# A graph-attention layer: another order of work at its head and its end, and edge loads issued by ScalarE

### Which function is being tuned?

```python
q, k, v = ((x @ W).reshape(8, 1354, 256) for W in (Wq, Wk, Wv))
a = einsum('hnd,hmd->hnm', q, k) * 256 ** -0.5 + 2 * adj
a = where(adj == 0, -1e6, a)
a = where(adj == 0, 0, softmax(a))
out = einsum('hnm,hmd->hnd', a, v).transpose(1, 0, 2).reshape(1354, 2048)
y = layernorm(x + out @ Wout)
```

### Which lines change?

At the head: eight value pieces are made before the first scores instead of four, and 12, 16, 4, 2 and 2 behind tiles 0 to 4 instead of 16, 16, 4 and 4 behind tiles 0 to 3. The first three tiles are turned at once instead of one tile later. In tile 4 the first half of V and of the first group are split before the exponential, and VectorE instead of GpSimd makes V's low part. The K load of the second head is issued in tile 5 instead of tile 1.

The 85 loads of edge tiles are issued by ScalarE just before its exponential; SyncE issued them before, after the same wait.

At the end: the last group gets a buffer of its own, `pt_lo_2`, where `turned[0]` lay, so its transfers wait for GpSimd's clearing of it and no longer for the product two groups earlier. The orders of all engines change, and the rows of the last three tiles are projected with the nodes on the partitions, straight into the form in which they are stored.

```diff
-V_FIRST = 0
-V_BEHIND = ((1, 2, 3, 4), (5, 6, 7, 8), (9,), (10,))
 V_PIECES = CG * TILES
+V_AHEAD = 2 * CG
+V_BEHIND = (range(8, 20), range(20, 36), range(36, 40), range(40, 42), range(42, V_PIECES))
+V_SOON = len(V_BEHIND) - 1
...
     pt_lo_t = [pt_lo_0, pt_lo_1]
+
+    def pt_lo_of(g):
+        return pt_lo_2 if g == GROUPS * H - 1 else pt_lo_t[g % 2]
+
     w2 = (wk2, wq2, wv2)
...
-        PAIRS = ((0, 1), (2, 3), (4, 5), (6, 7), (8,), (9,), (10,))
-        PAIR_BANK = (3, 3, 0, 1, 2, 3, 0)
+        LOTS = ((0, 1), (8, 9), (10,), (2, 3), (4, 5), (6, 7))
+        LOT_BANK = (3, 3, 3, 0, 3, 0)
...
-            for b in range(EDGES):
-                sp.wait_ge(e_stored[b], 16 * len(range(b, TILES, EDGES)))
             for i in range(H * TILES):
                 h, t = i // TILES, i % TILES
                 j, s = place(t)
-                if i + EDGES < H * TILES:
-                    b, _ = edge_buf(i + EDGES)
-                    sp.wait_ge(biased, i + 1)
-                    sp.dma_start(edge[b][:, :], escr[(i + EDGES) % TILES, :, :]).then_inc(e_loaded[b], 16)
...
                 if h < H - 1:
-                    if t == 1:
+                    if t == (5 if h == 0 else 1):
...
-                if i == len(V_BEHIND):
+                if i == V_SOON:
...
-                if t in (4, 5) and i != 5:
+                if t in (4, 5) and h > 0:
                     split_v(h, t - 4)
-                if i == 4:
-                    split_v(h, 1)
...
+            pool.wait_ge(q_ready, H * TILES)
+            pool.wait_ge(moved[0], SHUFFLE * (GROUPS * H // 2))
+            pool.wait_ge(moved_last[0], SHUFFLE_LAST * (GROUPS * H // 2))
+            nc.gpsimd.memset(pt_lo_2[3 * SQ:P, TILES - 1, :].bitcast(FP32), 0.0).then_inc(pt_clear, 1)
             shuffle_last(GROUPS * H - 1)
 
...
+            for n in range(3, V_AHEAD):
+                evacuate(n)
 
             act.wait_ge(consts, 3)
+            for b in range(EDGES):
+                act.wait_ge(e_stored[b], 16 * len(range(b, TILES, EDGES)))
 
             def exp(i):
                 b = i % 2
                 act.wait_ge(biased, i + 1)
+                if i + EDGES < H * TILES:
+                    e, _ = edge_buf(i + EDGES)
+                    act.dma_start(edge[e][:, :], escr[(i + EDGES) % TILES, :, :]).then_inc(e_loaded[e], 16)
...
-                if t in (4, 5) and i != 5:
+                if t in (4, 5) and h > 0:
                     values_high(h, t - 4)
-                if i == 4:
-                    values_high(h, 1)
...
+                behind = V_BEHIND[i] if i < len(V_BEHIND) else ()
                 for n in behind[:1]:
                     evacuate(n)
+                if i == END:
+                    high(begun(i) + 1, 0)
+                if i == V_SOON:
+                    for n in behind[1:]:
+                        evacuate(n)
+                    behind = ()
+                    values_high(0, 0)
+                    high(0, 0)
                 exp(i)
+                if i == V_SOON:
+                    values_high(0, 1)
                 for n in behind[1:3]:
                     evacuate(n)
-                if i == END:
-                    normalise(i)
                 if t in (2, TILES - 1) and begun(i) >= 0:
                     product_high(begun(i))
-                if t % 2 == 0 and t >= 2 and begun(i + 1) >= 0:
+                if t % 2 == 0 and t >= 2 and i not in (V_SOON, END) and begun(i + 1) >= 0:
                     high(begun(i + 1), 0)
-                if i < END:
-                    normalise(i)
+                normalise(i)
                 if t in (4, 6, 8) and begun(i) >= 0:
                     product_high(begun(i))
                 for n in behind[3:]:
...
             g = GROUPS * H - 1
             high(g - 1, 1)
             high(g, 0)
+            end_high(0)
+            product_high(g - 1)
             high(g, 1)
-            for n in range(3):
-                end_high(n)
-            product_high(g - 1)
-            deviation(0, TILES - 3)
+            end_high(1)
+            end_high(2)
+            deviation(0, LAST_TILES[0])
             product_high(g)
-            for b in range(3):
-                deviation(TILES - 3 + b, TILES - 2 + b)
+            for t in LAST_TILES:
+                deviation(t, t + 1)
...
-                if 0 < i < END:
+                if V_SOON <= i < END:
                     turn_blocks(i - 1)
+                if i == V_SOON:
+                    values_low(0)
+                    low(0, 0)
+                if i == V_SOON + 1:
+                    values_low(1)
                 if i == END:
+                    low(begun(i) + 1, 0)
                     denominator(i)
                 if t == TILES - 1 and begun(i) >= 0:
                     product_low(begun(i))
                 if i < END:
                     denominator(i)
+                if i < V_SOON - 1:
+                    turn_blocks(i)
                 if (t == 0 or t % 2 == 1 and t >= 3) and begun(i) >= 0:
                     low(begun(i), 1)
                     if begun(i) > 0:
                         add(begun(i) - 1)
                 if t == 2 and begun(i) >= 0:
                     product_low(begun(i))
-                if t % 2 == 0 and t >= 2 and begun(i + 1) >= 0:
+                if t % 2 == 0 and t >= 2 and i not in (V_SOON, END) and begun(i + 1) >= 0:
                     low(begun(i + 1), 0)
...
+            def values_low(half):
+
+                k0, k1 = HALVES[half]
+                dve.wait_ge(v_hi, half + 1)
+                nc.vector.tensor_tensor(v2[1][:, k0:k1, :], vraw[:, k0:k1, :], v2[0][:, k0:k1, :].bitcast(FP32),
+                                        ALU.subtract).then_inc(v_lo, 1)
...
+            def residual(n):
+
+                t0, t1 = LOTS[n][0], LOTS[n][-1] + 1
+                bank, rows = LOT_BANK[n] * BANK, min(P, N - t0 * P)
...
+            def last_residual(b):
+                t = LAST_TILES[b]
+                bank, rows = LAST_BANK[b] * BANK, min(P, N - t * P)
+                dve.wait_ge(y_done, GROUPS * H + b)
+                dve.wait_ge(z_made, len(LOTS) + b)
+                nc.vector.tensor_tensor(z[0:rows, t, :], ps[0:rows, bank:bank + D], z[0:rows, t, :], ALU.add
+                                        ).then_inc(z_made, 1)
...
             g = GROUPS * H - 1
+            residual(0)
             low(g - 1, 1)
             add(g - 2)
-            statistics(0)
+            statistics(LOTS[0], 1)
             low(g, 0)
+            end_low(0)
+            residual(1)
+            product_low(g - 1)
             low(g, 1)
-            for n in range(3):
-                end_low(n)
-            product_low(g - 1)
-            statistics(1)
+            end_low(1)
+            end_low(2)
+            residual(2)
             add(g - 1)
-            statistics(2)
-            statistics(3)
-            finish(0, 0, TILES - 3)
+            for n in (3, 4, 5):
+                residual(n)
+                statistics(LOTS[n], n + 1)
+            finish(0, 0, LAST_TILES[0])
             for b in range(3):
-                block_low(b)
-            block_add(0)
-            block_add(1)
-            statistics(4)
-            block_add(2)
-            statistics(5)
-            finish(1, TILES - 3, TILES - 2)
-            statistics(6)
-            finish(2, TILES - 2, TILES - 1)
-            finish(3, TILES - 1, TILES)
+                last_low(b)
+            for b in range(3):
+                last_residual(b)
+                statistics(LAST_TILES[b:b + 1], len(LOTS) + b + 1)
+            for b in range(3):
+                finish(b + 1, LAST_TILES[b], LAST_TILES[b] + 1)
...
             def rows_back(n):
-                bank = PAIR_BANK[n] * BANK
-                pe.wait_ge(y_added, GROUPS * (H - 1) + n + 1)
...
-                    pe.wait_ge(end_lo, n - 1)
-                for at, t in enumerate(PAIRS[n]):
+                bank = LOT_BANK[n] * BANK
+                pe.wait_ge(y_added, GROUPS * (H - 1) + place(LOTS[n][0])[0] + 1 - (GROUPS if n in (1, 2) else 0))
+                if n in (1, 2):
+                    pe.wait_ge(z_made, n)
+                if n == 3:
+                    pe.wait_ge(end_lo, 1)
+                if n > 3:
...
+            def project_rows(b):
+
+                n0 = b * P
+                n1 = min(n0 + P, COLS[-1])
+                bank = LAST_BANK[b] * BANK
+                pe.wait_ge(o_lo, GROUPS * H + b)
+                pe.wait_ge(y_added, GROUPS * H - 1)
+                for n, (d, (a, p)) in enumerate((d, ab) for d in range(DC) for ab in TERMS):
+                    last = nc.tensor.matmul(ps[0:n1 - n0, bank:bank + D], o2[a][:, d, n0:n1], wo2[p][:, d, :],
+                                            start=n == 0, stop=n == 5)
                 last.then_inc(y_done, 1)
 
             g = GROUPS * H - 1
             rows_back(0)
             project(g - 2)
+            attend(g - 1, 0, HALVES[0][1])
             turn_end()
```

(150 more changed lines are left out.)

### Where does the old version spend its time?

How to read it: one execution, slowest core, us unless ns; L and a number is a source line. 1 busy time by engine, 2 the same in 40 slices (tenths; PEclk the granted TensorE clock), 3 DMA queues, 4 the chain that set the end, 5 groups by cost and what they waited for, 6 DMA issues and landing times.

```text
span 964.4 us, 14740 instructions
## 1 busy us (share of the span) xinstructions
PE 927.1 (96%) x5623; PEld 849.4 (88%) x5623; DVE 629.1 (65%) x831; ACT 517.8 (54%) x595; POOL 420.9 (44%) x554
## 2 busy tenths in 40 slices
PE   6999999996999999999999999999999999999976
PEld 6999988875999999999999999999999999999876
DVE  5633330135686877786777777787878786878664
ACT  3333345435665656655674665566556655675530
POOL 0001010037444844583466366545854584467310
PEclk9999999997999999999999999999999999999977
DMA  8699996767889698979887989779697969867631
GB/s 300 238 382 362 359 361 212 257 181 190 231 192 243 165 262 186 245 162 263 212 213 183 278 177 231 213 201 226 196 249 189 257 147 253 208 171 175 155 52 58
DMA packets 176701, 213.06 MB, mean 221 GB/s; under 512 B 124248, under 2 KB 145350, under 8 KB 174584
## 3 DMA queue, kind: packets, MB, share of 16 engines
q1 hardware_dynamic: 161784, 183.67, 65.1%
q0 software_dynamic: 14848, 28.47, 15.9%
HBM read 110.70 MB, written 42.29 MB: 159 GB/s over the span
## 4 chain that ended last, share of the span: by engine, by line
PE 81%; DVE 7%; ACT 4%; DMA 3%; issue 3%; SPq 1%; POOL 0%; ACTq 0%; DVEq 0%
PE ps L995 32%; PE ps L972 27%; PE ps L938 12%; PE ps L953 5%; PE ps L1008 4%; DVE pt_lo L786 3%; DVE den L764 3%; ACT prob L614 1%; ACT pt_hi L632 1%; DMA qraw<-q_spill 1%; DMA v_spill<-v_out 1%; DMA land<-in_wk 1%; SPq L400 1%; PE ps L1054 1%; ACT o_hi L640 0%
## 5 line engine op out<-in xcount | busy, mean ns | idle before, releaser
L995 PE MATMUL ps<-pt_hi,v_hi 128*128 128x256 f32 (+3 forms) x880 | 256.0, 291 | 11.2 <-DVE pt_lo L786 11.2
L995 PE MATMUL ps<-pt_hi,v_lo 128*128 128x256 f32 (+3 forms) x880 | 254.5, 289 | 0.0
L995 PE MATMUL ps<-pt_lo,v_hi 128*128 128x256 f32 (+3 forms) x880 | 254.3, 289 | 0.0
L536 POOL DMA_DIRECT2D pt_lo<-turned x320 | 197.2, 624 | 96.9 <-PE ps L995 64.6
L614 ACT ACTIVATE prob<-prob,nmin 128x1354 f32<-128x1354 f32 x88 | 125.8, 1429 | 192.5 <-DVE nmin L756 191.4
L972 PE MATMUL ps<-k_hi,q_hi 128*128 128x512 f32 x528 | 195.9, 371 | 3.7 <-DVE nmin L756 2.0
L972 PE MATMUL ps<-k_lo,q_hi 128*128 128x512 f32 x528 | 196.0, 371 | 0.0
L972 PE MATMUL ps<-k_hi,q_lo 128*128 128x512 f32 x528 | 194.7, 369 | 0.0
L995 PEld LDWEIGHTS ps<-pt_hi,v_hi 128*128 128x128 f32 (+1 forms) x880 | 167.4, 190 | 14.3 <-issue 14.3
L494 POOL TENSOR_TENSOR q_hi<-qraw,zeros 128x256 fp32r<-128x256 f32 x88 | 69.1, 785 | 254.1 <-PE ps L972 215.5
L995 PEld LDWEIGHTS ps<-pt_lo,v_hi 128*128 128x128 f32 (+1 forms) x880 | 167.3, 190 | 0.0
(11 more groups left out here) (94 smaller groups left out, 1284.0 us busy)
## 6 DMA issues: line engine op xcount, KB each, us to landing
edge<-e_spill SPq DMA_DIRECT2D x85, 677.0 KB, 6.2
pt_lo<-turned SPq DMA_DIRECT2D x198, 88.0 KB, 4.9
pt_lo<-turned POOLq DMA_DIRECT2D x195, 88.0 KB, 4.3
kraw<-k_spill SPq DMA_DIRECT2D x8, 1354.0 KB, 7.7
qraw<-q_spill SPq DMA_DIRECT2D x8, 1354.0 KB, 12.9
v_spill<-v_out SPq DMA_DIRECT2D x40, 256.0 KB, 2.9
vraw<-v_spill SPq DMA_DIRECT2D x8, 1280.0 KB
e_spill<-edge SPq DMA_DIRECT2D x11, 677.0 KB, 9.4
```

Source lines behind the costliest of these rows:

```text
L536: pool.dma_start(dst[SQ * q:SQ * q + SQ, 0:nb, a * WIDE[j]:a * WIDE[j] + w], src[SQ * a:SQ * a + SQ, q:BLOCKS:4, 0:w]).then_inc(moved_last ...
L995: last = nc.tensor.matmul(o_ps[:, d, 0:c], v2[a][0:rows, k, d * P:(d + 1) * P], p, start=k == 0 and n == 0, stop=k == TILES - 1 and n == 2)
```

### How long did it take before?

| | |
|---|---|
| time, median of 3 runs (lowest to highest) | 966.92 us (966.78 to 967.04) |
| the profiled execution: time, span | 967.26 us, 964.4 us |
| TensorE (PE) busy | 927.1 us (96%) |
| VectorE (DVE) busy | 629.1 us (65%) |
| ScalarE (ACT) busy | 517.8 us (54%) |
| GpSimd (POOL) busy | 420.9 us (44%) |
| TensorE's share of the chain that ended last | 81% |

### What was expected?

TensorE was taken to bound the kernel nearly everywhere, so only the two ends could gain much. The sum was 966.9 - 10.5 (start) - 7 (finish) + 1 (edge loads) = 950.4 us; predicted 950 us, range 944 to 958.

### Did it help?

Slower: a run takes 2.3% more time than it did.

The changed kernel takes 988.61 us (median of 4 runs, 987.33 to 990.89) beside 966.85 us of the kernel before on the same chip: ratio 1.0231, 95% interval 1.0209 to 1.0253. It is 21.8 us slower, outside the predicted range of 944 to 958 us, and slower where faster was predicted.

The account below looks back on a forecast made before the run.

Parts of the forecast that it names:

- What an edge load costs on ScalarE: Before the exponential, 85 loads at about 0.60 us of ScalarE's time each; charged 1 us in all, at head boundaries.
- The middle has slack: Over the long middle, ScalarE waits long for the minimum in most tiles, so the added load issues cost little there.
- The head: At the kernel's start, shorter TensorE waits and less slow clock were to save some 10.5 us.
- The wait of 7.9 us for the split probabilities: TensorE's longest such wait, at the kernel's start; about 6 of the 7.9 us were to go.
- the 2.0 us for the minimum: TensorE's wait at the kernel's start, to go wholly because two value pieces now cover it: 2.0 us.
- 2 to 3 us of slow clock: At the kernel's start, where TensorE's clock is 0.50 in the 5 us from 230 on, 2 to 3 us saved.
- The end: At the kernel's finish, splitting for the previous product first and projecting the last rows directly were to save 7 us.
- the wait of 4.5 us: TensorE's wait near the finish, since the last group's second half is split before the previous product; about 4 us saved.
- the estimate of 3 us for the rest: In the tail, projecting the last rows directly, without turning them back, shortens projections run at clock 0.50: about 3 us.
- The sum for the orders: Savings at both ends of the kernel from the new orders together: 10.5 us at the start and 7 at the finish.
- The strongest way to slower: No slack: 0.60 us per issue delays ScalarE's split in half of 85 tiles, 25 us more, 975 us; chance of slower 0.03.

### Why was the prediction wrong?

The main cause of the 21.8 us: the 85 edge loads moved from SyncE's queue to ScalarE's and cost 41.8 us there, while the new orders gained 20.1 us. With the loads back on SyncE and all orders new (called the orders alone below) the kernel took 946.81 us; with the loads alone moved, in the kernel before, 1008.76 us, which is 41.8 us too (35 to 45 us by its interval).

- **What an edge load costs on ScalarE (1 us forecast, 41.8 us measured) is the step that failed.** It counted ScalarE's time alone, from the 0.60 us that one issue took on SyncE. For that it was about right: ScalarE's issue takes 0.33 us, and with all 85 issues kept but only a sixteenth of their bytes the kernel took 948.03 us, 1.2 us more than with the loads on SyncE. The price, put at nothing, lies in the transfer engines. SyncE issued the edge loads behind the small transfers that turn a group of tiles (the shuffle): in the third head, the shuffle of tiles 6 and 7 was issued from 443.24 to 454.83 us and the next three edge loads from 455.53 us on. ScalarE issued two of them inside the same shuffle (457.19 and 465.89 us, in 451.69 to 473.09 us). Its queue then held 28.6% of the engines' time, and the shuffle took 21.4 us instead of 15.1. The Trainium skill says in DMA: Bandwidth & Descriptors, section Queues, rings and completion order, that each transfer engine goes round between the queues that have work, packet by packet. The trace agrees as far as it shows that the three queues shared the engines in that time (51.3, 28.6 and 19.1%); the order of turns it does not show.
- **"The middle has slack" held for the engines and not for the transfers.** Before, the shuffles of tiles 6 and 7 and of tiles 8 to 10 landed 1.9 and 1.8 us in the mean before ScalarE needed them. No busy total shows that: it is found by comparing the last landing with the start of the reader. A slowing of 6.1 and 3.3 us left 0.0 and 0.3 us, twice in every head. TensorE then waited, and its mean granted clock fell: 1.00 in the window of 260 to 400 us before, 0.94 after. Against the kernel with the orders alone the spans differ by 43.2 us (988.9 - 945.7): 30.7 us are idle time of TensorE (57.5 - 26.8) and 12.5 us are added busy time for the same work (931.4 - 918.9). Not all of the idle time comes from late shuffles: its waits for the split groups grew by 22.8 us (29.3 - 6.5) and those for the split Q by 8.5 us (10.5 - 2.0): the load of Q for the second head took 22.9 us to land, where it took 18.3 us with the loads on SyncE.
- **When an edge load is issued matters, not its queue.** Issued by ScalarE with all their bytes, but mostly two at a time once a group had landed, the loads gave 948.57 us, 1.8 us more than on SyncE.
- **The head (10.5 us forecast) came out in its sum, in part by luck.** With the orders alone the second half of the first group's product ended at 234.73 us instead of 244.59, after the same number of matmuls: 9.9 us earlier. The wait of 7.9 us for the split probabilities became two of 1.3 and 2.1 us, so 4.5 us of it went and not 6; the 2.0 us for the minimum went as forecast; TensorE's busy time fell by 1.7 us, where 2 to 3 us of slow clock were forecast; and a wait of 1.7 us for Q before the first scores, which the forecast did not name, went as well. By the end of the last tile's scores 6.4 us of the gain were left (903.76 instead of 910.12); one new wait of 2.0 us for Q, in the second head, is part of what was given back.
- **The end (7 us forecast) was mis-sized.** From the last scores to the end of the span it took 41.9 us (903.76 to 945.7) instead of 54.3 (910.12 to 964.4): 12.4 us. TensorE's idle time in it fell by 4.1 us (14.9 to 10.8), close to the 4 us forecast for the wait of 4.5 us, which is gone altogether. What was too small is the estimate of 3 us for the rest: busy time fell by 8.2 us (39.4 to 31.2), with 244 matmuls in it instead of 261 and a mean granted clock of 0.96 instead of 0.79. The sum for the orders, 17.5 us forecast, was 20.1 us.
- **The strongest way to slower named the delayed split, for the wrong reason.** It gave 975 us, 25 us more, if each issue's 0.60 us delayed ScalarE's split in half of the tiles. The run with all issues and a sixteenth of the bytes (948.03 us) rules that reason out. The delay of the split was there, but it came from the shuffle's landing, and the loss was 41.8 us.

### What carries over to other kernels?

In this kernel the order of SyncE's issues was also a priority: edge loads, fetched three tiles ahead, came behind the urgent small transfers; issued by ScalarE, they took a share of the same engines. No run separates the order in which SyncE's program issues from the order within its queue. Before moving a transfer to another engine, look at the share of the transfer engines in that stretch, and at the margin between the last landing of the urgent transfer and the start of its reader, not at the issuing engine's idle time. The Trainium skill says in DMA: Bandwidth & Descriptors, section Issuing engines are not separate DMA queues, that issuing from several engines saves only the time of issuing; here that saving was bought with 41.8 us.

### What did the hardware show unexpectedly?

- The same edge load, 677 KB, took ScalarE 0.326 us to issue in the median of 85 (0.325 to 0.346), and SyncE 0.530 us in the kernel before (0.319 to 2.745).
- A single issue of an 80 KB shuffle transfer held SyncE for up to 8.5 us in the changed kernel and 4.6 us in the kernel before, with a median over all shuffle issues of 0.79 us in both: the median hides the stall. The stall is no sign of a loss by itself, for with the edge loads back on SyncE, at 946.81 us, the longest was 10.0 us.
- In the first head of the changed kernel the load of Q for the next head took 22.9 us from issue (251.42 us) to landing, with the rest of a K load ahead of it and two edge loads and a shuffle issued while it was under way, and TensorE waited 9.5 us for it; with the edge loads back on SyncE it took 18.3 us and cost 2.0 us.
